# Second attention: 144 unread bf16 products of 512 columns stand between its narrow products

### What is the reference?

```python
kv_latent = x @ W_to_kv.T                 # 64 wide
c = kv_latent @ W_compress.T              # 32 wide
ch = layer_norm(c) * ln_gamma + ln_beta
q = ch @ W_q_comp.T
k, v = jnp.split(ch @ W_kv_comp.T, 2, axis=-1)
q = q * cos + _rotate_half(q) * sin       # the same for k
scores = jnp.einsum('btd,bsd->bts', q, k) * scale
scores = jnp.where(causal[None], scores, jnp.float32(-1e+30))
o = jnp.einsum('bts,bsd->btd', softmax(scores), v)
z = o @ W_comp2lat.T
out = z @ W_to_kv + z @ W_out_res.T + b_out_res
```

### What does the change do?

A helper issues products of the bf16 identity with itself, repeated to 512 columns, on all 128 rows, into a bank that a later product overwrites, or that no other instruction uses at that time. Nothing reads them. Two follow each of the 16 rotations, three stand ahead of each of the 16 units' scores and three ahead of each weighted sum, and one ahead of each of the 16 tiles' output: 32 + 48 + 48 + 16 = 144.

```diff
+def stay_busy(pe, core, bank, times):
+
+    wide = spread_over(core.identb[:, :], 1, CH // P)
+    for _ in range(times):
+        pe.matmul(core.ps[:, bank, :].rearrange("p (a k) -> p a k", k=P), core.identb[:, :], wide, start=True, stop=True)
...
     def __init__(self, core, ctx, layer, units, query, keys, values, out, width):
+        self.core = core
...
         if u >= 2:
             pe.wait_ge(a.exp_ready, g * a.n + (u - 1))
+        stay_busy(pe, a.core, S_BANK + 2 * (u % 2), 3)
         for c0 in range(0, (qt + 1) * P, CH):
...
         pe.wait_ge(a.turn_ready, g * a.turns + a.first[u + 1])
         if u >= 2:
             pe.wait_ge(a.o_ready, g * a.n + (u - 1))
+        stay_busy(pe, a.core, O_BANK + u % 2, 3)
         for kb in range(qt + 1):
...
                         pe.matmul(ps[0:COMP, r, :], w_rot[:, r, :], compT[:, ch * CH:(ch + 1) * CH],
                                   start=True, stop=True).then_inc(rot_done, 1)
+                        stay_busy(pe, core, 5, 2)
...
                     if t >= 4:
                         pe.wait_ge(res_ready, t - 3)
+                    stay_busy(pe, core, t % 4, 1)
                     pe.matmul(ps[:, t % 4, 0:D], zT[:, t * P:(t + 1) * P], w_lat[:, :], start=True, stop=False)
```

### What did one profiled run look like?

One profiled execution on the slowest core, in us unless ns is written; L12 is line 12 of the kernel. 1 busy time (PEld: TensorE's weight loads), 2 busy tenths in 40 slices (PEclk: granted clock), 3 DMA queues, 4 the chain that ended last, 5 costly groups with the idle time before them and its releaser, 6 DMA issues. The chain is left out here.

```text
span 2680.1 us, 34490 instructions
## 1 busy us (share of the span) xinstructions
PE 2059.6 (77%) x12323; PEld 1490.6 (56%) x12323; DVE 1418.3 (53%) x3558; ACT 657.9 (25%) x1193; POOL 734.6 (27%) x1009
## 2 busy tenths in 40 slices
PE   4699999879935666389788888888856989975652
PEld 2344444657722565356657777777734654754442
DVE  4477764412246999933436666666686023245222
ACT  3255564112215333221110000000022211214220
POOL 4111110130050666213013333333300000006884
PEclk9699999889977999889895555555557995557997
DMA  3601200633120222100170000000001000045856
GB/s 106 134 2 49 49 1 2 223 106 107 60 76 26 71 74 76 40 0 1 44 117 1 1 1 1 1 1 1 1 0 34 0 10 0 1 135 135 189 99 143
DMA packets 112915, 141.93 MB, mean 53 GB/s; under 512 B 36423, under 2 KB 93292, under 8 KB 112748
## 3 DMA queue, kind: packets, MB, share of 16 engines
q1 hardware_dynamic: 97388, 112.46, 14.9%
q0 software_dynamic: 15360, 27.28, 5.0%
HBM read 96.66 MB, written 43.02 MB: 52 GB/s over the span
## 5 line engine op out<-in xcount | busy, mean ns | idle before, releaser
L708 DVE TENSOR_REDUCE a_negmax<-ps 128x1 f32<-128x512 f32 (+3 forms) x384 | 207.4, 556 | 82.9 <-PE ps L539 38.2
L1359 POOL TENSOR_TENSOR s_drive<-s_size,s_b_wide 128x1024 f32<-128x1024 f32 x64 | 150.9, 2359 | 137.9 <-DVE s_h L1514 70.6
L674 ACT ACTIVATE a_prob<-ps 128x1024 f32<-128x1024 f32 (+1 forms) x192 | 155.4, 811 | 109.8 <-PE ps L569 71.4
L1414 PE MATMUL ps<-ident,s_part 128*128 128x128 f32 x1024 | 130.3, 281 | 64.9 <-DVE s_part L1522 64.9
L1414 PEld LDWEIGHTS ps<-ident,s_part 128*128 128x128 f32 x1024 | 124.2, 195 | 75.6 <-DVE s_part L1522 70.8
L2083 PE MATMUL ps<-t_g,t_k_tok 128*128 128x16 f32 x512 | 119.0, 373 | 57.8 <-issue 57.8
L2017 POOL TENSOR_TENSOR t_k_tok<-t_packed,t_head_w 128x256 f32<-128x256 f32 x128 | 88.6, 714 | 254.2 <-PE ps L2086 254.2
L97 PE MATMUL ps<-ident,xn 128*128 128x128 f32 x256 | 52.2, 368 | 129.0 <-DVE xn L84 127.1
L2083 PEld LDWEIGHTS ps<-t_g,t_k_tok 128*128 128x128 f32 x512 | 113.9, 327 | 62.9 <-issue 62.9
L1514 DVE TENSOR_TENSOR_SCAN s_h<-ps,s_drive 128x1024 f32<-128x1024 f32 x64 | 146.6, 2290 | 2.6 <-POOL s_drive L1359 2.6
L2069 PE MATMUL ps<-t_wq,t_k_wide 128*128 128x48 f32 x512 | 121.9, 413 | 24.6 <-issue 22.9
(11 more groups left out here) (455 smaller groups left out, 4294.2 us busy)
## 6 DMA issues: line engine op xcount, KB each, us to landing
s_b_wide<-s_b_rows SPq DMA_DIRECT2D x32, 512.0 KB, 3.6
m_w_gu<-L_ffn_gate_up SPq DMA_DIRECT2D x64, 192.0 KB, 3.3
a_parts<-a_part SPq DMA_DIRECT2D x48, 128.0 KB, 2.0
a_q_stack<-a_parts SPq DMA_DIRECT2D x96, 64.0 KB, 2.9
a_k_stack<-a_parts SPq DMA_DIRECT2D x96, 64.0 KB, 2.9
m_w_d<-L_ffn_down SPq DMA_DIRECT2D x64, 96.0 KB, 3.7
m_w<-L_ffn_w13T SPq DMA_DIRECT2D x2, 2728.0 KB
m_xe_rows<-m_zeros SPq DMA_DIRECT2D x13, 384.0 KB, 5.7
```

The lines of the kernel that those rows point to most:

```text
L674: act.activation(prob[:, s % 2, i % 2 * 2:i % 2 * 2 + 2, q0:CH], ps[:, bank:bank + 2, q0:CH], ACT.Exp).then_inc(exp_ready, 1)
L708: dve.tensor_reduce(negmax[:, g % 2, r, h, i:i + 1], ps[:, PIECE_BANK + every % 2, 0:w], AX.X, ALU.max, negate=True).then_inc(max_ready, 1)
L1359: pool.tensor_tensor(drive[:, s % 2, :], dtx[:, c, span(i)], b_wide[:, i % WIDE, :], ALU.mult).then_inc(drive_ready, 1)
L1414: mm = pe.matmul(y_at(t, s % DC), part[:, s % 2, t * P:(t + 1) * P], ident[:, :], start=False, stop=s % PER_B >= PER_B - DC, skip_group_ch ...
```

### How long did it take before?

| | |
|---|---|
| Median of 3 runs | 2687.41 us (2685.7 to 2690.76) |
| The profiled execution's own time, and its span | 2681.8 us, 2680.1 us |
| TensorE matmul (PE) busy | 2059.6 us, 77% |
| TensorE weight load (PEld) busy | 1490.6 us, 56% |
| VectorE (DVE) busy | 1418.3 us, 53% |
| ScalarE (ACT) busy | 657.9 us, 25% |
| GpSimd (POOL) busy | 734.6 us, 27% |
| Mean granted clock of TensorE | 0.784 |

### Did it help?

New time over old: 1.0095, so slower.

The changed kernel takes 2712.97 us (median; 2709.13 to 2714.74) against 2686.55 us before: 26.4 us slower, ratio 1.0095 with a 95% interval of 1.0082 to 1.0107. The forecast was 2652 us, in a range of 2630 to 2705. The profiled execution has a span of 2707.4 us and a mean granted clock of 0.792 (before: 2680.1 us and 0.784).

A forecast was written before the change was run, and what follows sets the result against it. TensorE was taken to bound the second attention: rotations, attention and output 34.8 us less, the products between 7 less, together 42, less about 7 given back, so 35 us gained: 2652 us, range 2630 to 2705.

The forecast's parts named there:

- TensorE bounds the layer, so that what is added and what the clock gives back both lie on the path: Second attention: TensorE busy 27.4 of 27.4 us in rotations, 81.9 of 82.4 in attention, 27.6 of 27.6 in output.
- A third of the time on full-row products suffices to raise the clock: Rotations and attention: the inserted products' share at half clock lifts it; rotations 21.2 us, attention 63.8.
- A fifth in the output suffices: Output: the inserted products' share of the time at half clock lifts the clock, so the stage takes 17.6 us.
- The clock rises early in the attention and the stage falls from 82 to 64 us: Attention: at full clock 41.2 us plus 96 products at 0.235 us each, 63.8 us.
- a late rise and new waits together: Whole second attention: a late clock rise and new waits on ScalarE and VectorE give back about 7 us.
- At most 0.47 us for each product at half clock: All 144 inserted products: two of 512 columns fill 0.94 us at clock 0.50; about 0.235 us each at full clock.
- If the clock stays down everywhere, 62 to 68 us more: Rival, all stages: share too small, clock 0.50, 144 products at 0.43 to 0.47 us, about 2750 us; slower 0.24.
- both ways: Second attention: either the clock rises and 35 us are gained, or it stays at 0.50 and 62 to 68 are added.

### Why was the prediction wrong?

The kernel became 26.4 us slower because TensorE's clock stayed at 1.2 GHz (0.50) in the rotations and in the output, where 48 of the 144 unread products then were plain added work on the engine that bounds the stage. With these 48 taken out and the attention's 96 left in, the two stages went back from 44.90 and 39.96 us to 27.44 and 27.67, and the kernel took 2670.6 us, less than the 2686.1 of before.

- *TensorE bounds the layer, so that what is added and what the clock gives back both lie on the path.* This held. TensorE was busy 44.90 of 44.90 us in the rotations and 39.95 of 39.96 in the output after the change, and the differences of the stages add up to 26.25 us of the 26.4.
- *A third of the time on full-row products suffices to raise the clock.* This is the step that failed. The rotations had that third (two products behind each) and stayed at 0.50 for 45 us. The guess that a third suffices treated raising and holding as one thing. They are not: with 16 products in a row ahead of the rotations, which took 4.3 us and raised the clock to 1.00, the same two behind each rotation held it for the whole stage, and the rotations took 24.1 us. And with six behind each, the clock rose without a burst, after some 14 us. The evidence for the guess was thin: it came from transposes on 128 rows behind the layer, which the prediction took to raise the clock about 4 us after they began (the trace of the kernel before has their start at 2383.91 us and a mean clock of 0.63 from 2387 to 2390, 1.00 behind it, which makes it 5.3). Against it stood 7 us near the end of the attention in the kernel before, filled with products on all 128 rows (transposes, and sums of 33 columns), at 0.50 (the third figure from the end of the first line):

```profile
2328.00:2335.00 7.00, 7.00 (x35) 7.00 (x34) 0.76 (x4) 1.19 (x2) 0.00 (x0) 0.50 0.01 2
...
2327.70 1.95 PE L188 MATMUL ps<-ident,a_prob 128*128 128x128 f32 x8
2329.44 6.45 PE L198 MATMUL ps<-a_v,a_probT 128*128 128x33 f32 x30
```

No run varies the rows, the columns or the type of the unread products, so which of these made them raise the clock stays open.
- *A fifth in the output suffices.* It failed too: after the change the stage was entered at 1.00, was at 0.50 about 1 us later, and one product ahead of each tile didn't raise the clock again in the 39 us that were left. That this share can't hold the clock is not shown, as the fall can come from the latent product z ahead of the output, four products on 32 rows (eight records). With 16 more products ahead of the rotations and the output as in the change, the clock fell while z ran (0.81 in the first line, 0.50 in the second), and the output's first unread product came only at 2353.04:

```profile
2352.00:2353.00 1.00, 1.00 (x3) 0.04 (x1) 0.74 (x3) 0.59 (x1) 0.00 (x0) 0.81 0.00 0
2353.00:2354.00 1.00, 1.00 (x3) 0.52 (x3) 0.00 (x0) 0.59 (x1) 0.00 (x0) 0.50 0.00 0
...
2349.29 3.83 PE L2654 MATMUL ps<-a_compT,a_w_back 32*64 32x512 f32 x8
2353.04 0.61 PE L117 MATMUL ps<-identb 128*128 128x512 bf16 x1
```

Four products per tile held 1.00 from the stage's start to its end (32.5 us, at their own price). The original number, set as eight ahead of the first tile and eight ahead of the ninth, raised the clock again within the first eight and let the 16 tiles pass at 1.00 in 16.1 us.
- *The clock rises early in the attention and the stage falls from 82 to 64 us.* The size was right and the time of the rise wrong. It came 40 us in, and the stage took 84.85 us, 1.6 more than before. When 16 products in a row were set right ahead of the attention, it ran at 1.00 from its first score, and from there took 65.2 us instead of 83.5. The late rise thus cost 18.3 us, where the forecast had set aside 7 for a late rise and new waits together.
- *At most 0.47 us for each product at half clock.* Too low for the places they stood in: 17.46 / 32 = 0.55 us in the rotations, and 2.54 - 1.73 = 0.81 for one tile of the output (its 16 products added 12.29 us). The rest is in the changes between kinds of product, since the neighbours of an unread product take longer: a rotation 1.85 us instead of 1.71, a tile's own products 2.00 instead of 1.73. Two in a row behind a rotation add 2.81 - 1.71 = 1.10 us, six in a row 4.51 - 1.71 = 2.80, or 0.47 each.
- *If the clock stays down everywhere, 62 to 68 us more.* This was the strongest way to a slower kernel, with a chance of 0.24, and its mechanism is what happened in the rotations and, but for its first microsecond, in the output. The outcome was a mixture of both ways, which the range left out. On balance only the turning and z between attention and output gave something back, 5.1 us, since they ran at 1.00; what the rise gave back in the attention went into its own 96 products.

The number of products was enough and their place was not: the same 144, in groups of 16 behind the eighth and the sixteenth rotation and of 8 ahead of the first and the ninth output tile, made a kernel of 2663.7 us against 2687.9 before (ratio 0.9924, 0.9901 to 0.9946). Its profile gains in the attention (70.7 us instead of 83.3) and in the output (19.2 instead of 27.7), while the rotations still cost more than before (33.1 instead of 27.4).

The Trainium skill, "TensorE: Matmul & The Clock Gate", section "What's actually happening", says that the chip's activity monitor sets the clock by how busy TensorE has been recently. The trace agrees only in part: 16 products in a row raised the clock, but the rotations kept TensorE busy in every microsecond of 44.90, by the profile's count, and the clock stayed at 0.50. Being busy in the profile's sense wasn't enough here, and the measurement decides.

Open: why the rise in the attention comes so differently late. With the same products in the same order it came about 11 (two traces), 16, 40, 40 and 57 us after the stage began, in kernels that differ in what stands ahead of it, and eight executions of one kernel lay 25 us apart. Whether what stands ahead decides it, or chance, no run separates.

### What carries over to other kernels?

Raising TensorE's clock and holding it are two purchases: a group of wide products in one row (8 or 16 here) ahead of a stage buys the rise, and a thin sprinkle can hold it, but the same sprinkle from half clock may only add its own time. Read the granted clock stage by stage before and after, and price an inserted product at the low clock with what it adds to its neighbours' time, not at the high one. Where a stretch of small products stands between two stages (here the 16 products for v, or the four for z), a burst meant for the later stage belongs behind that stretch, not ahead of it.

### What did the runs show that I had not expected?

- Holding asks for less than raising: two products behind each rotation never raised the clock in 44.9 us, and held it at 1.00 for 24.1 us once it was up.
- One unread product alone between f32 products cost 0.81 us at half clock in the output, where one in a row of six behind a rotation cost 0.47.
- Eight products in a row carried eight output tiles (products on 64 rows) at 1.00 until the next eight, where one ahead of each tile didn't raise it in 39 us.
- The kernel with the attention's products alone was less steady than the one before: its eight executions spread over 25.5 us (2657.47 to 2682.92), the 16 of the kernel before beside them over 10.0 (2681.25 to 2691.29). Its longest had the lowest mean clock, 0.793, so a rise that comes earlier or later is the likely cause; the changed kernel, whose clock also rose in the attention, spread over only 5.6 us in four.
